# Turning the softmax maxima with a TensorE transpose instead of VectorE squares and a DRAM round trip

### What is the reference?

```python
# first layer: x = x + time_mix(layernorm(x)), not touched by the change
for c in range(6):                      # second layer: six nodes, each an attention of 8 heads
    nsrc = min(c + 1, 5)
    ...
    q = ew[c, 0] * (nodes[in_q] @ We[eq] + be[eq])
    k = ew[c, 1] * (nodes[in_k] @ We[ek] + be[ek])
    v = ew[c, 2] * (nodes[in_v] @ We[ev] + be[ev])
    # _mha: qh, kh, vh of 8 heads of width 16
    scores = jnp.einsum('bqhd,bkhd->bhqk', qh, kh) / jnp.sqrt(16)
    attn = jax.nn.softmax(scores, axis=-1)
    ctx = jnp.einsum('bhqk,bkhd->bqhd', attn, vh)
    nodes[c] = act_w[c] * (ctx @ wo) + q
out = layernorm(nodes[5])
```

### What was edited?

The turn is done by one TensorE transpose per group, 128 x 32 into 32 rows of 128 in a bank of the score ring, which VectorE copies to SBUF. Four DMAs carry these rows straight to q_aug, SBUF to SBUF, in place of one store to DRAM and two loads. The two splitting operations, which stood with the VectorE transpose ahead of a step's first reduction, now each follow the reduction of a half in that step. The transpose and its eviction stand in the first half of the next step, and the DMAs in the step after that.

```diff
--- before.py
+++ after.py
@@ -72,7 +72,6 @@
         x2_dram = dram("x2_dram", [B, P, NCH, D])
         node_dram = dram("node_dram", [SPILLED + 1, B, P, S])
         rden_dram = dram("rden_dram", [2, H, S])
-        rows_dram = dram("rows_dram", [2, 2, 2, HG // 2, BANK])
 
 
         with ExitStack() as first:
@@ -102,8 +101,8 @@
         out_g = sb("out_g", [P, D])
         out_b = sb("out_b", [P, D])
         max_neg = sb("max_neg", [P, 2, NR])
-        max_part = sb("max_part", [P, 2, 2, 2, NR // 2])
-        max_turn = sb("max_turn", [P, 2, 2 * NR])
+        max_part = sb("max_part", [P, 2, HG, 2, CPB])
+        max_rows = sb("max_rows", [2 * NR, 2, P])
         stats = sb("stats", [P, 2 * B + 1, CPB, 6])
         meanvar = sb("meanvar", [P, 2 * B + 1, CPB, 2])
         vareps = sb("vareps", [P, 2 * B + 1, CPB])
@@ -123,8 +122,8 @@
 
         p_wt, p_we, p_be, p_fold, p_mt, p_mk, p_mv, p_mr, p_mo, p_mt2 = sems(
             "p_wt p_we p_be p_fold p_mt p_mk p_mv p_mr p_mo p_mt2")
-        p_st, p_mx, p_ctx, p_kh, p_qh, p_v, p_o, p_ft, p_bo = sems(
-            "p_st p_mx p_ctx p_kh p_qh p_v p_o p_ft p_bo")
+        p_st, p_mx, p_turn, p_ctx, p_kh, p_qh, p_v, p_o, p_ft, p_bo = sems(
+            "p_st p_mx p_turn p_ctx p_kh p_qh p_v p_o p_ft p_bo")
 
         a_td, a_wt, a_we, a_be, a_fold, a_xT, a_ek, a_er, a_r1, a_node = sems(
             "a_td a_wt a_we a_be a_fold a_xT a_ek a_er a_r1 a_node")
@@ -143,8 +142,8 @@
             "d_time d_weights d_out d_src d_x2in d_q d_k")
         d_rden_out, d_rden_in, d_last_den = sems("d_rden_out d_rden_in d_last_den")
         d_x, d_x2_out, d_spill = ([sem(f"{n}{b}") for b in range(B)] for n in ("d_x", "d_x2_out", "d_spill"))
-        d_rows, d_max_in, d_ctx, d_den, d_x2_last, d_ones = (
-            [sem(f"{n}{i}") for i in range(2)] for n in ("d_rows", "d_max_in", "d_ctx", "d_den", "d_x2_last", "d_ones"))
+        d_max_in, d_ctx, d_den, d_x2_last, d_ones = (
+            [sem(f"{n}{i}") for i in range(2)] for n in ("d_max_in", "d_ctx", "d_den", "d_x2_last", "d_ones"))
 
         C_TD, C_MIX, C_OMM, C_LNG, C_LNB = 0, 1, 4, 7, 8
         C_EW, C_ACTW, C_BQ, C_BK, C_BQF, C_BV, C_BO = 9, 27, 33, 39, 45, 51, 57
@@ -218,11 +217,6 @@
 
             hg, qh = divmod(g, NHALF)
             return (qh * (H // HG) + hg) * (P // GPU)
-
-        def finished(s):
-
-            G, rest = divmod(s + LOOKAHEAD, NCH)
-            return [G - 1] if rest == 0 and 0 < G <= GROUPS else []
 
         def max_row(hj, qt):
             return hj % 2 * (NR // 2) + hj // 2 * CPB + qt
@@ -428,7 +422,7 @@
                 if k == 0 and chunk == 0:
                     if g == 0 and u < 2:
                         e.wait_ge(d_ones[u], DMA * 2)
-                    e.wait_ge(d_max_in[G % 2], DMA * 2 * (G // 2 + 1))
+                    e.wait_ge(d_max_in[G % 2], DMA * HG * (G // 2 + 1))
                 first = (h % 2) * ROWS
                 e.matmul(bk[:, :],
                          k_aug[first:first + AUG, u % 2, h // 2, chunk * P:(chunk + 1) * P].bitcast(F32R),
@@ -456,6 +450,14 @@
                                 k_aug[first:first + SPLIT, u % 2, h // 2, half_of(kh)].bitcast(F32R), start=True, stop=True)
                 if kh == 1:
                     done.then_inc(p_mx, 1)
+
+            def turn_maxima(G, at):
+                where["max", G] = at
+                bk = free_bank(at)
+                e.wait_ge(v_cmb, G + 1)
+                e.transpose(bk[0:2 * NR, 0:P], max_part[:, G % 2, :, :, :].rearrange("p j i t -> p (j i t)"),
+                            ident[:, :]).then_inc(p_turn, 1)
+                freed[at] = (v_neg, G + 1)
 
             def weighted(z, columns, first, last):
 
@@ -557,6 +559,9 @@
                             scores(s, 2 * half + k)
                         if w < GROUPS * TILES:
                             maxima(w, k)
+                    G = (s + LOOKAHEAD - 2) // NCH
+                    if half == 0 and s % NCH == 3 and 0 <= G < GROUPS:
+                        turn_maxima(G, next_bank())
                     if half == 0 and product:
                         product()
                     if 0 <= z < STEPS:
@@ -959,31 +964,35 @@
             def split_high(G):
                 e.wait_ge(v_mx, TILES * (G + 1))
                 step(e.tensor_copy(max_part[:, G % 2, :, 0, :].bitcast(F32R),
-                                   max_neg[:, G % 2, :].rearrange("p (o t) -> p o t", o=2)))
+                                   max_neg[:, G % 2, :].rearrange("p (j t) -> p j t", j=HG)))
 
             def split_low(G):
                 after()
                 e.tensor_tensor(max_part[:, G % 2, :, 1, :].bitcast(F32R),
-                                max_neg[:, G % 2, :].rearrange("p (o t) -> p o t", o=2),
+                                max_neg[:, G % 2, :].rearrange("p (j t) -> p j t", j=HG),
                                 max_part[:, G % 2, :, 0, :], ALU.subtract).then_inc(v_cmb, 1)
 
-            def turn_squares(G):
-
+            def evict_rows(G):
                 if G >= 2:
-                    e.wait_ge(d_rows[G % 2], DMA * (G // 2))
-                e.wait_ge(v_cmb, G + 1)
-                e.transpose(max_turn[:, G % 2, :], max_part[:, G % 2, :, :, :].rearrange("p o i t -> p (o i t)")).then_inc(v_neg, 1)
+                    e.wait_ge(d_max_in[G % 2], DMA * HG * (G // 2))
+                e.wait_ge(p_turn, G + 1)
+                e.tensor_copy(max_rows[:, G % 2, :], bank[where["max", G]][0:2 * NR, 0:P]).then_inc(v_neg, 1)
 
             for s in range(-LOOKAHEAD, LAST_STEP):
-                for G in finished(s):
-                    split_high(G)
-                    split_low(G)
-                    turn_squares(G)
                 for half in range(2):
                     w = 2 * (s + LOOKAHEAD) + half
                     if w < GROUPS * TILES:
                         maxima(w)
                     stages(s, half)
+                    G = (s + LOOKAHEAD - 1) // NCH
+                    if s % NCH == 2 and 0 <= G < GROUPS:
+                        if half == 0:
+                            split_high(G)
+                        else:
+                            split_low(G)
+                    G = (s + LOOKAHEAD - 2) // NCH
+                    if half == 0 and s % NCH == 3 and 0 <= G < GROUPS:
+                        evict_rows(G)
                 for i, k in late_stages(s):
                     mix(i, k)
 
@@ -1153,25 +1162,18 @@
                     e.dma_start(k_aug[first:first + 2, buffer, :, :].rearrange("p r (t s) -> p (r t) s", s=P),
                                 ones[:, :].rearrange("p (o s) -> p o s", o=1).to_broadcast([2, PAIRS * NCH, P])).then_inc(d_ones[buffer], DMA)
 
-            def store_rows(G):
-                r = G % 2
-                e.wait_ge(v_neg, G + 1)
-                if G >= 2:
-                    e.wait_ge(d_max_in[r], DMA * 2 * (G // 2))
-                e.dma_start(rows_dram[r].rearrange("o i r (t b x) -> b (o i r t) x", t=CPB, b=CPB), max_turn[:, r, :]
-                            ).then_inc(d_rows[r], DMA)
-
-            def load_rows(G):
+            def move_max(G):
                 u, g = divmod(G, GPU)
                 hg, qh = divmod(g, NHALF)
                 r = G % 2
-                e.wait_ge(d_rows[r], DMA * (G // 2 + 1))
+                e.wait_ge(v_neg, G + 1)
                 if u >= 2 and g == 0:
                     e.wait_ge(p_st, HG * UC * (u - 1))
-                for parity in range(2):
+                for j in range(HG):
+                    parity, pair = divmod(j, 2)
                     first = parity * ROWS + SPLIT
-                    e.dma_start(q_aug[first:first + 2, u % 2, hg * HG // 2:(hg + 1) * HG // 2, half_of(qh)],
-                                rows_dram[r, parity]).then_inc(d_max_in[r], DMA)
+                    e.dma_start(q_aug[first:first + 2, u % 2, hg * HG // 2 + pair, half_of(qh)],
+                                max_rows[j * 2 * CPB:(j + 1) * 2 * CPB, r, :]).then_inc(d_max_in[r], DMA)
 
             def move_ctx(G):
                 u, g = divmod(G, GPU)
@@ -1237,10 +1239,9 @@
                 u, r = divmod(s, UC)
                 nxt, prev = u + 1, u - 1
                 if half == 0:
-                    for G in finished(s):
-                        store_rows(G)
-                    for G in finished(s - 1):
-                        load_rows(G)
+                    G = (s + LOOKAHEAD - 3) // NCH
+                    if s % NCH == 4 and 0 <= G < GROUPS:
+                        move_max(G)
                     G = (s - 9) // NCH
                     if s % NCH == 1 and 0 <= G < GROUPS and G % GPU:
                         move_ctx(G)
```

### What does the profiler show before the change?

The page is one execution under the profiler, slowest core; times in us unless marked ns, Lnnn a source line. Parts: engine busy times, 40 slices in busy tenths (PEclk is TensorE's granted clock), DMA queues, the critical chain, the costliest instruction groups (busy, mean ns, idle before and its releaser), DMA issues.

```text
span 2421.7 us, 46309 instructions
## 1 busy us (share of the span) xinstructions
PE 2305.5 (95%) x18043; PEld 877.8 (36%) x18043; DVE 2064.1 (85%) x2319; ACT 1835.7 (76%) x3425; POOL 464.4 (19%) x594
## 2 busy tenths in 40 slices
PE   6699999999999999999999999999999999999996
PEld 3433333333333333333333333333333333333332
DVE  6588779889889889889889889888888988989883
ACT  3236667888888888888888888888888888878675
POOL 1321212112112112112112112112112112123101
PEclk8579889999999999999999999999999999999898
DMA  3312224144144144143134134134134224234101
GB/s 96 81 32 46 44 44 80 30 87 74 38 88 77 40 84 77 44 80 77 48 76 77 49 66 77 43 63 79 43 61 86 40 58 86 41 65 86 35 21 46
DMA packets 85944, 149.37 MB, mean 62 GB/s; under 512 B 33738, under 2 KB 48350, under 8 KB 85726
## 3 DMA queue, kind: packets, MB, share of 16 engines
q0 software_dynamic: 28800, 96.49, 20.7%
q1 hardware_dynamic: 56926, 49.94, 8.6%
HBM read 41.97 MB, written 14.91 MB: 23 GB/s over the span
## 4 chain that ended last, share of the span: by engine, by line
PE 74%; DMA 9%; DVE 7%; ACT 3%; issue 3%; POOL 2%; SPq 1%; POOLq 0%; ACTq 0%; DVEq 0%
PE ring L433 32%; PE context L477 28%; DMA rden_bc<-rden_dram 6%; DVE max_neg L957 4%; DMA rden_dram<-rden_pack 2%; PE wide L455 2%; PE ring L383 2%; PE ring L375 2%; PE ring L394 2%; PE ring L408 2%; ACT e_ring L709 2%; PE ring L403 2%; ACT raw L722 1%; POOL ctxT L1048 1%; PE ring L306 1%
## 5 line engine op out<-in xcount | busy, mean ns | idle before, releaser
L957 DVE TENSOR_REDUCE max_neg<-wide 128x1 f32<-128x1024 f32 x1536 | 1845.3, 1220 | 259.0 <-PE wide L455 255.0
L709 ACT ACTIVATE e_ring<-ring 128x512 f32<-128x512 f32 x3072 | 1668.9, 596 | 353.5 <-PE ring L433 233.7
L455 PE MATMUL wide<-k_aug,q_aug 48*128 48x512 f32 x3072 | 1141.5, 452 | 34.0 <-DVE max_neg L957 20.4
L433 PE MATMUL ring<-q_aug,k_aug 50*128 50x512 f32 x3072 | 1142.6, 450 | 2.6 <-ACT mixing_xT L578 1.5
L477 PE MATMUL context<-e_ring,v_aug 128*32 128x256 f32 (+1 forms) x10768 | 951.7, 425 | 23.5 <-ACT raw L722 23.4
L433 PEld LDWEIGHTS ring<-q_aug,k_aug 50*128 50x128 f32 x3072 | 466.5, 187 | 760.9 <-ACT e_ring L709 541.1
L455 PEld LDWEIGHTS wide<-k_aug,q_aug 48*128 48x128 f32 x3072 | 462.7, 188 | 63.5 <-DVE max_neg L957 40.8
L477 PEld LDWEIGHTS context<-e_ring,v_aug 128*32 128x32 f32 x10768 | 214.8, 108 | 520.4 <-issue 361.7
L265 POOL DMA_DIRECT2D src<-node_dram x40 | 23.7, 591 | 672.7 <-PE ring L394 672.7
L1048 POOL TENSOR_TENSOR ctxT<-ctxT,rden_bc 128x1024 f32<-128x1024 f32 x23 | 54.4, 2365 | 320.4 <-DMA rden_bc<-rden_dram 320.4
L1031 POOL CAST q_part<-q_part 128x512 fp32r<-128x512 f32 x48 | 29.4, 612 | 323.7 <-ACT q_part L638 323.4
(11 more groups left out here) (228 smaller groups left out, 801.1 us busy)
## 6 DMA issues: line engine op xcount, KB each, us to landing
k_aug<-k_part POOLq DMA_DIRECT2D x144, 256.0 KB, 6.8
q_aug<-q_part POOLq DMA_DIRECT2D x144, 256.0 KB, 7.3
src<-node_dram POOLq DMA_DIRECT2D x40, 512.0 KB, 3.9
ctxT<-raw SPq DMA_DIRECT2D x384, 32.0 KB, 2.0
rden_bc<-rden_dram SPq DMA_DIRECT2D x23, 512.0 KB
node_dram<-node_ring SPq DMA_DIRECT2D x16, 512.0 KB, 2.9
q_aug<-rows_dram SPq DMA_DIRECT2D x192, 8.0 KB
node_ring<-in_L_attn_x SPq DMA_DIRECT2D x4, 512.0 KB, 4.8
```

The costliest lines, as they stand in the source:

```text
L433: e.matmul(bk[:, :], k_aug[first:first + AUG, u % 2, h // 2, chunk * P:(chunk + 1) * P].bitcast(F32R), q_aug[first:first + AUG, u % 2, h / ...
L455: done = e.matmul(wide[w % 2][:, half_of(kh)], q_aug[first:first + SPLIT, u % 2, h // 2, q0:q0 + P].bitcast(F32R), k_aug[first:first + SPL ...
L709: e.activation(e_ring[:, n % E_SLOTS, :], bank[where["st", n]][:, :], ACT.Exp, scale=EXP_SCALE).then_inc(a_exp, 1)
L957: e.tensor_reduce(max_neg[:, G % 2, row:row + 1], wide[w % 2][:, :], AX_X, ALU.max, negate=True).then_inc(v_mx, 1)
```

### What were the times without the change?

| | us |
|---|---|
| median of 3 runs | 2423.66 (2422.84 to 2424.01) |
| profiled execution | 2423.66 |
| its span in the profile | 2421.7 |
| TensorE matmul busy | 2305.5 (95%) |
| VectorE busy | 2064.1 (85%) |
| ScalarE busy | 1835.7 (76%) |
| GpSimd busy | 464.4 (19%) |

### Did it help?

Run time went up by 1.4%.

The changed kernel takes 2454.36 us (median of 4 runs, 2446.44 to 2464.94) against 2423.25 us before: 1.0135 times as long, 95% interval 1.0095 to 1.0175, so 31 us slower. Its profiled execution took 2448.04 us with a span of 2446.1 us.

The account below looks back on a forecast made before the run. The prediction took TensorE to set the pace, with VectorE almost as full. Minus 15, plus 24, plus about 5 gave 14 us slower; with VectorE catching up it forecast 10 us slower, 2434 us, range 2413 to 2456 us.

Parts of the forecast that it names:

- the VectorE block: VectorE's three small operations at a group's end delay the maxima matmul; spreading them over three halves gains 15 us.
- the transpose: One float32 TensorE transpose per group, 0.2 to 0.3 us with the switch in and out; 96 add about 24 us.
- the ring bank: The transpose takes a turn of three ring banks, so scores matmuls need a later exponential: 0 to 0.2 us per group, about 5 us.
- time in which VectorE catches up: The TensorE transpose gives VectorE time to catch up, so the forecast is 10 us slower instead of the plain sum's 14.
- VectorE almost as full as TensorE: In a half step without a product, VectorE's reduction takes 1.220 us while TensorE repeats every 1.23 us.
- The DRAM round trip: The DRAM round trip of the maxima has steps to spare before the scores need them; removing it shortens nothing.
- The strongest way to the other side: Transpose costs only 0.1 us, hidden in TensorE's waits, no ring wait: 20 us gained less 10, 2414 us; faster 0.27.

### Why the prediction had the direction right and the size too small

The prediction was 2434 us, 10 us slower, in a range of 2413 to 2456; measured were 2454 us, 31 us slower, under 2 us from the upper end of the range. It summed three terms (minus 15 us for the VectorE block, plus 24 us for the transpose, plus about 5 us for the ring bank), took off 4 us for time in which VectorE catches up, and left out another term of 25 to 27 us. The kernels differ in the TensorE clock that they were granted too (mean 0.963 to 0.970 of full speed, lower only before 380 us and behind 2150 us). "At equal clock" stands below for two numbers: the rate in 65 groups at full clock, for 96 groups, and a fit to 87 recorded executions. By them the changed kernel is 36 and 33 us slower than the one before.

**The main cause: TensorE waits for the low part of the split.** The change puts this small VectorE operation behind the newest reduction and the transpose that reads it only half a step later in the program. A reduction starts when its tile is made, near the end of a TensorE half (a pair of scores matmuls and what goes with it, 1.23 us), and lasts 1.22 us, so it ends well into the next half, and the split behind it comes after TensorE has reached the transpose. TensorE stands before 91 of the 96 transposes, 37.9 us in all; in the 65 groups at full clock it stands 0.34 us each time, and 0.26 us of this remain in the time of a group. With nothing else changed than the transpose and its eviction moved half a step later, the kernel took 2416.7 us, 0.9982 of the kernel before, instead of 1.0135: 37 us less, 25 to 27 us of it at equal clock. With both splits ahead of the reduction again and the transpose left in place it took 2427.1 us (1.0013). The prediction priced each operation and asked what VectorE's work does to TensorE's other matmuls, but not when the input of the new one is ready. The rows for that were at hand in the kernel before. The reduction of a group's last tile ends at 1231.46 + 1.22 = 1232.68 us, 0.80 us after TensorE has begun its next half:

```profile
1231.46 1.22 DVE L957 TENSOR_REDUCE max_neg<-wide 128x1 f32<-128x1024 f32 x1 [0.43 <-PE wide L455]
1231.88 0.49 PE L433 MATMUL ring<-q_aug,k_aug 50*128 50x512 f32 x1
```

**The block of three small operations: right in mechanism, and right in size at equal clock, the size in part by luck.** The old block did hold up the maxima matmul (the one that makes the tile to be reduced), and spreading the block removes that. With only these operations spread, and still the VectorE transpose and the DRAM round trip, the kernel took 2396.6 us, 0.9867 of the kernel before it (0.9832 to 0.9902), a gain of 32 us where 15 were forecast. But its granted clock was higher (0.970 against 0.963); at equal clock the gain is 14 to 17 us. The term was sized by the idle time shown before the maxima matmuls, 20.4 us in the profile. That is the sum of 24 waits, and none of them lies in the 65 groups at full clock. The 0.24 us by which each block delays a maxima matmul does not show as idle time, since the scores matmul ahead is listed as 0.50 us long and covers it. So the 15 us were taken from waits that are not this delay, and came out right in part by luck. The halves behind the block lost 0.19 us each in the mean of the 65 groups, and 0.04 us of that came back two steps on. The prediction also called VectorE almost as full as TensorE, at 1.22 us for each 1.23 us. VectorE has more room than that: reductions of 1.22 us that follow one another at once start 1.12 us apart (three of them in 3.46 us, behind the block).

**The transpose: about as forecast.** Added unread to the kernel before, it lengthens its half by 0.23 us, 22.5 us in all, and the kernel by 12 to 14 us, 18 to 21 at equal clock. With the wait out of the way, turning with TensorE instead of VectorE (the transpose half a step later, against the old kernel with the small operations spread) costs 1.15% or 28 us by the ratios, 20 us by the medians, 23 to 25 us at equal clock; 24 had been said. That comparison holds the eviction and the direct DMAs as well.

**The bank of the ring: next to nothing.** Of the 5 us forecast for the lost turn, 1.6 to 1.7 us are seen at equal clock between the unread transposes with and without it.

**The 4 us taken off for VectorE catching up: not shown.** The first half two steps behind the unread transpose became shorter by 0.02 us in the mean of the 65 groups, 1.5 us for 96.

**The DRAM round trip: nothing seen against it.** The scores matmuls of the kernel before waited 2.6 us in all, 1.5 us of it for ScalarE, and no wait of theirs or of their weight loads is put down to the load of the maxima, so there was next to nothing to gain. With the store and the load one step nearer to the scores, in the run that spread the small operations, the kernel was at its fastest. No run changed the route alone.

By the ratios of these kernels: spreading minus 1.33%, turning with TensorE plus 1.15%, the wait plus 1.53%, together plus 1.35%, 33 us. At equal clock the same three steps are minus 14 to 17 us, plus 23 to 25 us and plus 25 to 27 us, together plus 33 to 36 us. The ratios of the single steps are larger because the two kernels in the middle of this chain were granted more clock (0.970) than those at its ends (0.964 and 0.966). Why they were is open.

The strongest way to the other side had been a transpose hidden in time that TensorE lost to VectorE anyway, 2414 us. The kernel with the transpose half a step later comes near it with 2416.7 us, but not for that reason: its transpose lengthens the half to 1.45 us and is not hidden, and at equal clock this kernel is 6 to 10 us slower than the one before.

On which engine should turn such a block, the Trainium skill's page "VectorE: DVE Perf Modes", section "Rules for kernel authors", calls VectorE's transpose the fastest for 32 x 32 blocks and names TensorE for a full 128 x 128. This case agrees for the first: 211 ns on VectorE, which then need no eviction, against 269 ns on TensorE plus an evicting copy of 269 ns on VectorE. The page "TensorE: Matmul & The Clock Gate", section "Part 4: PE-mode transpose", says that the output goes to PSUM and needs a VectorE copy afterwards; here this copy is longer than the VectorE transpose that it replaces.

### What carries over to other kernels?

Before giving work to the engine that sets the pace, look in the timeline for when its input is ready: an operation that is ahead in program order can end too late if it stands behind a long one on its own engine, and moving the consumer by half a step was worth 25 to 27 us here at equal clock, 37 us as measured. Small operations that depend on each other cost a nearly full engine their whole chain when they stand together (0.66 us between two reductions) and 0.07 to 0.13 us each when each follows an operation that it doesn't depend on; try that alone first, as it was the best kernel of all. Size a stall by the distance between the starts of repeated instructions, not by the idle column, since a long matmul row can cover it. And compare kernels in a stretch where both had the same clock: here about half of a gain of 32 us was the clock.

### What was not expected of the hardware?

VectorE overlaps the ends of neighbouring instructions that don't depend on each other by some 0.1 us. In the kernel before, the first reductions behind the block start 1.12 us apart, though each is 1.22 us long:

```profile
1233.34 3.46 DVE L957 TENSOR_REDUCE max_neg<-wide 128x1 f32<-128x1024 f32 x3
```

A split of 0.17 us between two reductions moved their starts 1.21 us apart (1224.10 and 1225.31), so it costs 0.09 us where VectorE has no time left, and nothing where VectorE would have waited for TensorE's next tile at 1.23 us. Dependent operations started 0.03 to 0.11 us after the end of the one ahead. Spreading three operations for each of 96 groups lowered VectorE's busy time from 2064.1 to 2042.9 us, with the same instructions.
